# A decoder block on one core: shared experts moved in units of two batches into the attention iterations, and rows of the routed tiles gathered through 0/1 products in place of being scattered

## What was changed

Shared experts go in 8 units of 2 batches. Unit u is made of 10 "up" chunks (12 products of 256 columns, then tanh on ScalarE, two products on VectorE, a high part on ScalarE, a low part on GpSimd) and 2 "down" chunks of 30 products. Units 0 to 6 lie at 8 places of the iterations from 6 on; unit 7 runs beside the routing after the attention. The weights of the routed experts are allocated for the whole kernel, and the attention's tiles borrow the part of that space that is not yet filled; 14 weight pieces (6 shared, 8 routed) are split in iterations 0 to 7, nine in iterations 17 to 19, seven beside the last unit. All score tiles share three banks in one order. The rows after the second attention are stored in HBM as they are; 0/1 products on TensorE turn the routing into a table of row numbers and weights per tile, and GpSimd gathers each tile's rows with an indirect DMA.

```diff
+NORMS = (4, 4, 4, 2, 2)
+PAIR = 2 * P
+UNITS = B // 2
+PLACES = 8
+RING = (0, 1, 3)
+EARLY, LATE = 8, 9
+ITERATION_PIECES = {0: (0, 1), 1: (2, 3), 2: (4, 5), 3: (6, 7), 4: (8, 9), 5: (10, 11), 6: (12,), 7: (13,),
+                    B + 1: (14, 15, 16), B + 2: (17, 18, 19), B + 3: (20, 21, 22)}
+LAST_PIECES = tuple(range(23, 30))
...
+    def wait_bank(self, pe, t, kind, b, f):
+
+        i = self.place[t, kind, b, f] - len(RING)
+        if i >= 0:
+            t, kind, b, f = self.order[i]
+            pe.wait_ge(t.s_maxed if kind == "max" else t.s_exped, FILLS * b + f + 1)
+
+
+def chunk(b, place):
+
+    u, odd = divmod(b - 6, 2)
+    if u < 0 or u > UNITS - 2:
+        return None
+    if odd:
+        return ("up", u, (3, 4, None, 5, 6, 7, 8, 9)[place]) if place != 2 else None
+    if place in (3, 4):
+        return ("down", u - 1, place - 3) if u else None
+    return ("up", u, place - 5) if place > 4 else None
...
+        def unit_tanh(act, u, s):
+
+            i = STEPS * u + s
+            act.wait_ge(u_up, i + 1)
+            if i >= 4:
+                act.wait_ge(u_hlo, i - 3)
+            act.activation(ut[:, i % 4, :], su[bank_of(u, s)][:, 0:PAIR], ACT.Tanh, scale=0.5 / WSCALE).then_inc(u_th, 1)
...
+        def unit_swiglu(dve, u, s):
+
+            i, t, bank = STEPS * u + s, ut[:, (STEPS * u + s) % 4, :], su[bank_of(u, s)]
+            dve.wait_ge(u_th, i + 1)
+            dve.scalar_tensor_tensor(out=t, in0=t, scalar=1.0, in1=bank[:, 0:PAIR], op0=ALU.add, op1=ALU.mult
+                                     ).then_inc(u_act, 1)
+            dve.wait_ge(u_act, i + 1)
+            dve.scalar_tensor_tensor(out=t, in0=t, scalar=0.5 / WSCALE ** 2, in1=bank[:, PAIR:2 * PAIR], op0=ALU.mult,
+                                     op1=ALU.mult).then_inc(u_hid, 1)
...
+        def unit_up(pe, u, s):
+            i, bank, buf = STEPS * u + s, bank_of(u, s), u % 2
+            e, j = divmod(s, IC)
+            if s == 0:
+                pe.wait_ge(A.s_x2lo, 2 * u + 2)
+                if u and u < UNITS - 1:
+                    pe.wait_ge(u_y, u)
+            elif u < UNITS - 1:
+                pe.wait_ge(u_hid, i)
...
+            for m in range(2):
+                n = 0
+                for c in range(EC):
+                    at = slice(c * I + j * P, c * I + (j + 1) * P)
+                    for h, x in ((0, xu_hi), (0, xu_lo), (1, xu_hi)):
+                        ins = pe.matmul(su[bank][:, m * PAIR:(m + 1) * PAIR], wsh[:, e, m, h, at], x[:, buf, c, :],
+                                        start=(n == 0), stop=(n == 3 * EC - 1))
+                        n += 1
+            ins.then_inc(u_up, 1)
...
             def body(b, a0, a1, a2, p, c, d):
                 if c:
                     stack_k(C, b - 3)
                 if a2:
                     exp_scores(A, b - 1, True, range(0, 2))
+                share(b, 0)
                 if d:
                     values_cross(b - 4, 0, done(b - 1))
...
+            def fetch(n):
+
+                if n == 0:
+                    pool.wait_ge(s_x2d, 16 * (B + 1))
+                    pool.wait_ge(f_idx, 1)
+                if n >= XR:
+                    pool.wait_ge(f_xT, n - XR + 1)
+                pool.indirect_dma_start(xin[:, n % XR, :], None, x2d,
+                                        bass.IndirectOffsetOnAxis(ap=idx[:, n:n + 1], axis=0)
+                                        ).then_inc(f_xin[n % XR], 16)
...
+            def rows_of(j):
+
+                if j >= 2:
+                    dve.wait_ge(f_placed, j - 1)
+                r = row_of[:].rearrange("p k b -> p (k b)")[:, 2 * j:2 * j + 2]
+                dve.tensor_tensor(at_row[j % 2], over_e(row_no[:], 2), r.unsqueeze(2).to_broadcast([P, 2, P]),
+                                  ALU.is_equal).then_inc(f_at, 1)
...
+            def place(j):
+
+                pe.wait_ge(f_marks, 1 if 2 * j < B else 2)
+                pe.wait_ge(f_at, j + 1)
+                for i in range(2 * j, 2 * j + 2):
+                    ins = pe.matmul(placed, at_row[j % 2][:, i % 2, :], marks[:, i, :, :].rearrange("p v n -> p (v n)"),
+                                    start=(i == 0), stop=(i == BK - 1))
+                ins.then_inc(f_placed, 1)
```

More of the change, by code:

```diff
@@ L67, with __init__, bank, bank_of @@
     pass
+class Fills:
+    def __init__(self, order):
+        self.order, self.place = order, {fill: i for i, fill in enumerate(order)}
+    def bank(self, t, kind, b, f):
+        return RING[self.place[t, kind, b, f] % len(RING)]
+    def wait_bank(self, pe, t, kind, b, f):
[12 more added lines that the diff above has]
+    return ("up", u, place - 5) if place > 4 else None
+def bank_of(u, s):
+    return (s + 1) % 2 if u == UNITS - 1 else 0
+def before(b, place):
+    return chunk(b, place - 1) if place else chunk(b - 1, PLACES - 1)
 def build(nc, a, out):
@@ L207, in split_high, with piece @@
[L207 to L220, removed]
+        def piece(i):
+            return wsh[:, i // 3, i % 3, :, :] if i < NSH * 3 else wr[:, i - NSH * 3, :, :]
@@ new lines, in load_piece, with split_high, split_low @@
+        def load_piece(sp, i):
+            row = NE * 3 + i if i < NSH * 3 else i - NSH * 3
+            if i >= 2:
+                sp.wait_ge(s_xwlo, i - 1)
+            sp.dma_start(wst[:, i % 2, :], a["wx"][row]).then_inc(s_wst[i % 2], 16)
+        def split_high(act, i):
+            act.wait_ge(s_wst[i % 2], 16 * (i // 2) + 16)
+            act.activation(piece(i)[:, 0, :], wst[:, i % 2, :], ACT.Copy, scale=WSCALE).then_inc(s_xwhi, 1)
+        def split_low(dve, i):
+            dve.wait_ge(s_xwhi, i + 1)
+            dve.scalar_tensor_tensor(out=piece(i)[:, 1, :], in0=wst[:, i % 2, :], scalar=WSCALE, in1=piece(i)[:, 0, :],
+                                     op0=ALU.mult, op1=ALU.subtract).then_inc(s_xwlo, 1)
@@ new lines, in unit_high, with unit_low @@
+        def unit_high(act, u, s):
+            i = STEPS * u + s
+            act.wait_ge(u_hid, i + 1)
+            if s == 0 and u:
+                act.wait_ge(u_down, 2 * u)
+            act.activation(hu_hi[:, s, :], ut[:, i % 4, :], ACT.Copy).then_inc(u_hhi, 1)
+        def unit_low(pool, u, s):
+            i = STEPS * u + s
+            pool.wait_ge(u_hhi, i + 1)
+            pool.tensor_tensor(hu_lo[:, s, :], ut[:, i % 4, :], hu_hi[:, s, :], ALU.subtract).then_inc(u_hlo, 1)
+        def unit_swiglu(dve, u, s):
[6 more added lines that the diff above has]
+                                     op1=ALU.mult).then_inc(u_hid, 1)
@@ new lines, in unit_sum @@
+        def unit_sum(dve, u):
+            dve.wait_ge(u_down, 2 * u + 2)
+            if u:
+                dve.wait_ge(u_sum, 16 * u)
+            dve.scalar_tensor_tensor(out=stage[:], in0=su[0].rearrange("p (t c) -> p t c", t=2), scalar=1.0 / WSCALE,
+                                     in1=x_all[:, 2 * u:2 * u + 2, :], op0=ALU.mult, op1=ALU.add).then_inc(u_y, 1)
+        def unit_up(pe, u, s):
[7 more added lines that the diff above has]
+                pe.wait_ge(u_hid, i)
+            elif s == 1:
+                pe.wait_ge(u_y, u)
+            else:
+                pe.wait_ge(u_hid, i - 1)
+            for m in range(2):
[7 more added lines that the diff above has]
+            ins.then_inc(u_up, 1)
@@ new lines, in unit_down @@
+        def unit_down(pe, u, t):
+            pe.wait_ge(u_hlo, STEPS * (u + 1))
+            n = 0
+            for s in range(STEPS):
+                e, j = divmod(s, IC)
+                for x, h in ((hu_hi, 0), (hu_hi, 1), (hu_lo, 0)):
+                    ins = pe.matmul(su[0][:, t * E:(t + 1) * E], x[:, s, t * P:(t + 1) * P],
+                                    wsh[:, e, 2, h, j * E:(j + 1) * E], start=(n == 0), stop=(n == 3 * STEPS - 1))
+                    n += 1
+            ins.then_inc(u_down, 1)
@@ L244, in pipeline, with list_fills @@
             body(B + 3, 0, 0, 0, 0, 0, 2)
+        order = []
+        def list_fills(b, a0, a1, a2, p, c, d):
+            add = lambda t, kind, n, *fs: order.extend((t, kind, n, f) for f in fs)
+            if a2:
+                add(A, "exp", b - 1, 0, 1)
+            if c:
+                add(C, "max", b - 3, 0, 1)
+            if a2:
+                add(A, "exp", b - 1, 2, 3, 4)
+            if c:
+                add(C, "max", b - 3, 2, 3)
+            for f in range(5, FILLS):
+                if a2:
+                    add(A, "exp", b - 1, f)
+                if c:
+                    add(C, "max", b - 3, *((f - 1,) if f < FILLS - 1 else (6, 7)))
+            if a1:
+                add(A, "max", b, 0, 1, 2, 3)
+            if c:
+                add(C, "exp", b - 3, 0, 1, 2, 3)
+            if a1:
+                add(A, "max", b, 4, 5)
+            if c:
+                add(C, "exp", b - 3, 4, 5)
+            if a1:
+                add(A, "max", b, 6, 7)
+            if c:
+                add(C, "exp", b - 3, 6, 7)
+        pipeline(None, list_fills)
+        fills = Fills(order)
```

(220 more changed lines are left out.)

539 lines of the change are left out of this document (254 added, 285 removed).

## The computation

```python
x = _layernorm(x + _L0_attn_ref(x, ...), axis=-1)              # 16 heads, differential, group norm
x = _layernorm(x + _L0_xattn_ref(x, ctx_512, ctx_512), axis=-1) # 32 query heads, 8 key heads
x = _layernorm(x + _L0_ffn_ref(x, ...), axis=-1)

def _L0_ffn_ref(x, w_router, wg, wu, wd, sg, su, sd):
    E, TOPK, H, I, NSH = (8, 2, 256, 640, 2)
    ...
    scores = jax.nn.sigmoid(logits)
    topk_w, topk_i = jax.lax.top_k(scores, TOPK)
    topk_w = topk_w / jnp.sum(topk_w, axis=-1, keepdims=True)
    ...
    gate = jax.nn.silu(jnp.einsum('th,eih->tei', xt, wg))
    up = jnp.einsum('th,eih->tei', xt, wu)
    expert_out = jnp.einsum('tei,ehi->teh', gate * up, wd)
    out = jnp.einsum('te,teh->th', comb, expert_out)
    sgate = jax.nn.silu(jnp.einsum('th,jih->tji', xt, sg))
    sup = jnp.einsum('th,jih->tji', xt, su)
    out = out + jnp.einsum('tji,jhi->th', sgate * sup, sd)
    return out.reshape(b, s, h)
```

## The kernel as it stood

| | before |
|---|---|
| median of 3 runs | 1010.35 us |
| profiled execution, own time | 1017.54 us |
| profiled execution, span | 1015.7 us |
| TensorE busy (PE) | 871.1 us (86%) |
| VectorE busy (DVE) | 649.5 us (64%) |
| ScalarE busy (ACT) | 513.7 us (51%) |
| GpSimd busy (POOL) | 217.1 us (21%) |
| mean granted TensorE clock | 0.86 |

### Profiler output for the unedited kernel

The page is one execution under the profiler, slowest core; times in us unless marked ns, Lnnn a source line. Parts: engine busy times, 40 slices in busy tenths (PEclk is TensorE's granted clock), DMA queues, the critical chain, the costliest instruction groups (busy, mean ns, idle before and its releaser), DMA issues. The chain is left out here.

```text
span 1015.7 us, 19465 instructions
## 1 busy us (share of the span) xinstructions
PE 871.1 (86%) x7471; PEld 548.6 (54%) x7471; DVE 649.5 (64%) x1476; ACT 513.7 (51%) x941; POOL 217.1 (21%) x321
## 2 busy tenths in 40 slices
PE   3877889998889998899967787999999999999980
PEld 1444455554554545555434354556557787888760
DVE  2357677677776657777553488766856566666643
ACT  3444566656565545666444144444535555555543
POOL 3112111122211222111110007700001222223234
PEclk9667799888787857898575799999999999999995
DMA  7190000000000000000000116813311232322225
GB/s 219 55 260 7 7 7 6 7 2 6 7 7 6 7 1 6 7 1 2 2 1 1 60 54 183 263 53 125 106 58 33 47 48 48 49 49 45 46 32 170
DMA packets 40552, 53.07 MB, mean 52 GB/s; under 512 B 9488, under 2 KB 35344, under 8 KB 40464
## 3 DMA queue, kind: packets, MB, share of 16 engines
q1 hardware_dynamic: 33312, 42.49, 13.9%
q0 software_dynamic: 7152, 9.34, 5.5%
HBM read 33.14 MB, written 18.68 MB: 51 GB/s over the span
## 5 line engine op out<-in xcount | busy, mean ns | idle before, releaser
L1483 PE MATMUL ps<-wr,xr_hi 128*128 x624 | 129.7, 300 | 0.0
L575 DVE TENSOR_REDUCE c_qs<-ps 128x4 f16<-128x512 f32 x128 | 82.5, 689 | 66.1 <-PE ps L808 65.7
L1185 POOL DMA_INDIRECT acc<-y_sb,xin x39 | 60.8, 1560 | 271.0 <-ACT y_sb L1253 271.0
L575 DVE TENSOR_REDUCE a_qs<-ps 128x4 f16<-128x512 f32 x128 | 83.6, 690 | 41.8 <-PE ps L808 41.8
L1483 PE MATMUL ps<-xg_hi,wsh 128*128 128x512 f16 x320 | 103.2, 385 | 5.8 <-DVE xg_lo L1360 5.8
L1224 ACT ACTIVATE th<-ps 128x384 f32<-128x384 f32 (+1 forms) x118 | 57.3, 485 | 82.1 <-PE ps L1483 81.9
L445 ACT ACTIVATE a_pt<-ps 128x512 f32<-128x512 f32 x128 | 75.0, 601 | 45.4 <-PE ps L833 44.5
L1483 PE MATMUL ps<-wr,xr_lo 128*128 x312 | 93.6, 300 | 0.0
L445 ACT ACTIVATE c_pt<-ps 128x512 f32<-128x512 f32 x128 | 69.9, 600 | 44.9 <-PE ps L833 44.7
L1367 DVE SCALAR_TENSOR_TENSOR th<-th,ps 128x384 f32<-128x384 f32 (+1 forms) x118 | 65.0, 551 | 33.8 <-ACT th L1224 33.6
L1229 ACT ACTIVATE hs<-th 128x384 f16<-128x384 f32 x78 | 36.6, 470 | 79.4 <-DVE th L1370 79.4
(11 more groups left out here) (214 smaller groups left out, 1809.4 us busy)
## 6 DMA issues: line engine op xcount, KB each, us to landing
wst<-in_wx SPq DMA_DIRECT2D x30, 640.0 KB, 4.1
xs<-zero SPq DMA_DIRECT2D x1, 5031.0 KB, 19.6
xin<-xs SPq DMA_DIRECT2D x39, 129.0 KB, 2.1
a_x<-in_x SPq DMA_DIRECT2D x16, 128.0 KB, 2.0
x_row<-in_x SPq DMA_DIRECT2D x1, 2048.0 KB, 10.3
acc<-x_row SPq DMA_DIRECT2D x4, 512.0 KB, 5.8
x_row<-acc SPq DMA_DIRECT2D x8, 256.0 KB, 4.7
out<-x_row SPq DMA_DIRECT2D x8, 256.0 KB, 2.1
```

Of the source, the lines that this page charges most:

```text
L575: dve.tensor_reduce(qs[:, c:c + 4, f % 4, USED], t.sc[:, f % 2, :].rearrange("p (j n) -> p j n", j=4), AX.X, ALU.max, negate=True).then_in ...
L1185: pool.indirect_dma_start(acc, bass.IndirectOffsetOnAxis(ap=row, axis=0), y_sb[:, n % 2, :], None, compute_op=ALU.add).then_inc(f_acc, 16)
L1483: ins = pe.matmul(o, l[x], r[y], start=(first and n == 0), stop=(last and n == m - 1), skip_group_check=not (first and last))
```

## Forecast, written ahead of the run

It took TensorE as nearly full in the attention, partly through a slow clock, waiting in order for VectorE and ScalarE, and as bounding the routed tiles. Sum: 1010 - 133 + 63 + 12 = 952 us, range 905 to 1000.

## On the chip

New time over old: 1.0661, so slower.

The kernel with the change takes 1078.17 us (median of 10 runs, 1070.28 to 1083.09) against 1010.2 us before (10 runs). The ratio is 1.0661, with a 95% interval of 1.0632 to 1.0691: 6.6% slower. 952 us were forecast.

A forecast was written before the change was run, and what follows sets the result against it.

The forecast's parts named there:

- the forecast gave it 75: Attention iterations: 63 us given back by the moved shared-expert work plus about 12 us for weight pieces and shared banks.
- three banks with the weight pieces: Attention and drain: eight moved pieces, nine in the drain and score tiles sharing three banks add about 12 us.
- the stage of 195.5 us: Shared-expert stage between attention and routed tiles, 568.8 to 764.2 us: removed, with its products kept.
- The rest: Between attention and routed tiles: routing, product tables, row gathers' landing and seven VectorE weight splits, estimated at 62 us.
- the saving: Between attention and routed tiles: removing the shared-expert stage, less what remains there, saves about 133 us.
- what the moved units give back: Last 14 attention iterations: 9.5 us of added TensorE work each, estimated to cost 4.5 us each, 63 us.
- its mean, 34.4 in 50 us: Attention iterations: VectorE busy 34.4 of 50 us, beside TensorE's 46.4, which was called nearly full.
- one sign only: Attention iterations: a busier TensorE may be granted more clock, part of the reason for 4.5 us per iteration.
- a row of 0.86: Attention iterations: granted clock 0.86, with TensorE busy 46.4 of 50 us, so nearly full partly because slow.
- The scenario for the other side: Attention: chunks add in full, bank and activation waits 2 us more; 161 us plus 12 gives 1050 us; slower 0.09.
- The routed tiles and the last norm: After the shared-expert stage: routed tiles, 5.7 us each and bound by TensorE, and the final norm stay unchanged.

## Looking back

### Why the prediction was wrong

The main cause of the slowdown: the attention grew by 179.5 us, where the forecast gave it 75, and the stage after it lost only 122.4. Most of the growth is not the time of the products that were moved in. It comes first from the activations of the moved units (tanh, two products, high and low part after each chunk of 12 products, on ScalarE, VectorE and GpSimd), which alone, without any matrix product of these units, ended the attention 70.6 us later; then from TensorE's wait for the one PSUM bank that all chunks share, and from the bank that the attention's score tiles lost. In the terms of the forecast: the seven units cost 138.8 us (748.3 against 609.5 without them) in place of 63, and three banks with the weight pieces 40.7 (609.5 against 568.8 before) in place of 12.

Adding one part after another to a kernel that has all of the change but the seven units, and four PSUM banks for the score tiles, the attention ends at:

| what is there | attention ends | step | kernel, median |
|---|---|---|---|
| no units, four banks | 568.1 us | | 895.41 us |
| the units' activations alone, on SBUF rows | 638.7 us | +70.6 | 963.44 us |
| three banks for the score tiles | 661.4 us | +22.7 | 984.48 us |
| all products, TensorE does not wait for the chunk before | 700.2 us | +38.8 | 1026.93 us |
| TensorE waits for the chunk's bank: the change | 748.3 us | +48.1 | 1078.17 us |

The ends are of one execution each; the medians of the whole kernel step by 68.0, 21.0, 42.5 and 51.2 us. With the products, ScalarE and VectorE also wait for them again, so that waiting is inside the 38.8. The steps depend on the order. Three banks alone, without units, cost 41.4 us (609.5 against 568.1), and with three banks there the activations cost 51.9 (661.4 against 609.5). With TensorE waiting for the bank, leaving out 1106 of the 1260 products took 83.6 us off the attention (to 664.7), not 38.8; and with so few products the same wait cost 3.3 us, not 48.1. So 86.9 us belong to the products and the wait together.

- That the stage of 195.5 us goes and that a stage for routing and one unit stays was right. The rest was put at 62 us and took 73.1, so the saving was 122.4 us and not 133. In the middle of that stage VectorE is the limit: 22.72 of 25 us busy, with TensorE at 10.86 and a clock of 0.55, in the windows of the kernel with the change:

```profile
775.00:800.00 25.00, 10.86 (x52) 8.02 (x52) 22.72 (x41) 6.92 (x13) 4.79 (x5) 0.55 0.27 89
```

The chain of waits shows 60 down products at either end of the stage: 7.85 us for the last of the moved units, 6.74 us for the one that stayed.

- The step that failed: what the moved units give back, "some fills TensorE's waits, and a busier engine may be granted more clock, so I estimate 4.5 us per iteration". Measured, they cost 9.9 (138.8 / 14). For the products that reasoning held: without the wait for the bank they cost 38.8 us in 14 iterations, 2.8 each, TensorE's idle time in them fell from 113.5 to 73.4 us, and the clock rose from 0.75 to 0.94. But the sum counted TensorE alone. The units' tanh, products and high and low parts had no term, and cost 70.6 us, 5.0 per iteration. VectorE was given by its mean, 34.4 in 50 us; before the change, each iteration from 6 to 14 had one part with TensorE full and one with VectorE 93% busy (10.88 of 11.76 us), and the activations lengthened the second part by about their VectorE time (3.9 us for 3.8 with seven chunks, 1.9 for 1.9 with three).
- The clock was also counted with one sign only, and from a row of 0.86, where the stretch of the 14 iterations had 0.78. With the activations alone the clock in the 14 iterations fell from 0.83 to 0.74, and the same 3282 products took 341.9 us in place of 317.5: 24.4 of the 68.7 us that those iterations grew by; the other 44.3 are TensorE idling. The two waits for banks show the same. Three banks in place of four, without units, made TensorE idle 9.1 us more and be busy 23.8 us longer (clock 0.80 for 0.83); the wait for the chunk's bank 22.8 and 24.2 (0.89 for 0.94). That idling between bursts caused the falls is argued from the rows, not shown by a run of its own.
- The scenario for the other side, in which every chunk adds its full 9.5 us per iteration and the waits for the previous chunk's activation and for one of three banks add 2 more, gave the attention 173 us with the 12, near the measured 179.5. It named the right waits, but its sum came near by luck: the wait for the chunk's bank cost 3.4 per iteration (48.1 / 14), the products 2.8 without it and 6.0 with it (83.6 / 14), and the activations' own 5.0 were not in it. The Trainium skill, "Perfetto Trace Analysis", section "Optimizing Tensor Performance", asks that independent groups of products rotate through different PSUM banks so that their evacuation overlaps the next group; the 48.1 us of waiting for one bank agree with it, though no run here rotates the chunks.
- Three banks and the weight pieces were put at 12 us together. The pieces cost nothing in sum (568.1 us with them and four banks, against 568.8 before); the three banks cost 22.7 us beside the activations and 41.4 without. With three banks in one order a self-attention fill waits for a reduction of cross-attention (10.7 us of such waits in TensorE's rows without units, none of note with four banks).
- The routed tiles and the last norm stayed as forecast: 251.5 and 252.2 us.

Open: the three banks were not tried against four with all products in place, since the units hold the fourth bank; and the 70.6 us are not split between VectorE's and ScalarE's share. The run without the bank wait also moves what the activations read from PSUM to SBUF; tanh takes 0.42 us there and 0.38 in the change, the first product of VectorE 0.42 and 0.41 (medians).

### What to carry to other kernels

Before work is moved into a loop to fill an engine's gaps, cut one iteration into parts and look at which engine is full in each: a mean of 69% on VectorE hid a part at 93%, and there the added VectorE work cost its own time. Price all the engines that the moved work uses, and the buffers that it takes away: here the activations and one PSUM bank fewer for the score tiles cost 93 us, and the products 39 without and 87 with their wait for a single bank. The size of a wait in the rows is not its price: 50.3 us of waits on that bank cost 3.3 us with few products, and 41.4 us of them cost 48.1 with all, half of it as longer busy time of TensorE at a lower clock.

### What the runs showed of the hardware

The granted clock moved both ways with what else was in the iterations, for the same 3282 products of the attention: 317.5 us of busy TensorE at 0.83 with nothing added, 341.9 us at 0.74 with work added to VectorE, ScalarE and GpSimd only (four banks). On three banks it was 0.75 with that work, and rose to 0.94 with the units' products in as well. One part of an iteration where TensorE is never idle took 18.45 us at 0.87 in the kernel before, and in the next iteration 22.89 us at 0.66, with the same products:

```profile
269.68:288.13 18.45, 18.45 (x194) 10.60 (x193) 11.29 (x27) 11.23 (x19) 2.80 (x6) 0.87 0.01 2
299.89:322.78 22.89, 22.89 (x195) 12.21 (x193) 11.40 (x27) 11.33 (x19) 2.80 (x6) 0.66 0.01 2
```

One product of 256 columns of the change shows 0.27 us at the higher level (granted clock 1.00 from 387.40 to 388.00) and 0.42 at the lower (0.50 from 391.82 to 392.24), in two rows of its timeline (start, us, engine and line); such products overlap, the next starting 0.11 and 0.21 us later:

```profile
387.61 0.27 PE L352 MATMUL ps<-xu_lo,wsh 128*128 128x256 f16 x1
...
391.82 0.42 PE L352 MATMUL ps<-xu_lo,wsh 128*128 128x256 f16 x1
```
